# One completion signal per expert unit on TensorE instead of four

## The chip, the cores and the metric

One core of a Trainium2 chip runs the whole program. The metric is the device time of one execution in microseconds (us); the kernel before takes 595.32 us, the median of three executions (594.83 to 595.9). Engines are called PE (TensorE), DVE (VectorE), ACT (ScalarE), POOL (GpSimd) and SP (SyncE, which here only issues transfers).

## The reference

`x` is 32 blocks of 128 tokens with 128 features. The result is

- `x1 = x + attention(layernorm(x), ctx)`: 16 heads of 64, queries from the normalised rows, keys and values from `ctx`, a softmax per row, an output projection with a bias.
- `out = x1 + moe(layernorm(x1))`: each token picks the best 2 of 16 experts, weighted by a softmax of the two logits. An expert computes `gu = t @ Wgu + bgu`, whose even columns are `gate` and odd ones `up`; `gate = min(gate, 7)`, `up = clip(up, -7, 7)`, `h = (up + 1) * gate * sigmoid(1.702 * gate)`, and `h @ Wd + bd`.

## The kernel before

The kernel has two stages that overlap. In the first, 16 pairs of token blocks pass through attention, in 8 steps each. As each pair is done, its tokens are sorted by expert: POOL scatters each chosen token's row, with its weight and its destination, into a table in HBM (`places`) by an indirect DMA (line 814).

The second stage is the experts. The sorted rows are taken in 40 *blocks*. A block holds two tiles of 128 rows, each tile of one expert; from block 18 on, each third block, and the last one, hold one tile that is made of two halves of 64 rows (`tiles`, line 321). The blocks pass through a software pipeline of five stages. In *unit* q every engine works on several blocks at once:

- SP loads the rows of blocks ahead of time into 12 buffers.
- PE (lines 1617 to 1650) does four parts: it turns the rows of block q (`T`, line 1624), multiplies block q-1 by the gate and up weights (`GU`, lines 1631 to 1633), turns the inner rows of block q-3 (`HT`, line 1640), and multiplies block q-4 by the down weights (`D`, lines 1648 to 1649). Each part ends with its own semaphore update: `t_mm`, `gu_mm`, `ht_mm`, `d_mm`. Each product has a bias matmul (line 1591) and three f16 matmuls of high and low halves (lines 1384 to 1386). Ahead of every third GU, PE's sequencer loads a word that holds six expert numbers and takes it apart (`load_experts`, line 1596).
- ACT copies the turned rows of block q out of PSUM (`bT`, line 671, after `t_mm`), copies the high half of the turned inner rows of block q-3 (`hT` HI, line 677, after `ht_mm`), makes the sigmoid of block q-1 (`sig`, line 682, after DVE's `gate`), and, at the start of a unit, scales the outputs of block q-5 (`z`, line 663, after `d_mm`).
- DVE makes `glu` and `hidden` of block q-2 (lines 1349 and 1352), then `gate` and `up` of block q-1 out of PSUM (line 1360, after `gu_mm`), then the low half of the turned inner rows of block q-3 (`hT` LO, line 1365, after ACT's high half).
- POOL sends the output rows of block q-5 to HBM with one indirect DMA per tile (line 928). A send waits for `z`, and also for `t_mm` (first tile) or `gu_mm` (second tile), which only sets its place in time.

Each engine runs its instructions in the order written; a wait holds everything behind it on that engine. The order within a unit is that of the lists above, and `over_last` (line 298) sets how units lie beside the last attention steps: units 0 to 12 lie beside steps of the last two pairs, units 13 to 15 beside three pieces of DVE work that sort the remaining blocks (`table`), and units 16 to 44 alone. In a unit that lies beside a step, PE does the unit first and then the step; ACT does `z`, the step, then the rest of its unit; DVE and POOL do the step first.

PSUM has eight banks. For blocks up to 8 (`TWO`, line 337) there is one bank for turned inner rows, so HT of block v waits until DVE has made the low half of block v-1; from block 9 on there are two, and HT waits for block v-2.

When the last send has landed, SP loads the results back, DVE adds the two of each token to `x1`, and ACT's queue writes the output.

Of the kernel before, what the change touches and what calls it, by code (L numbers as in the profile page):

```python
# [30 lines left out]
P = 128  # L31
# [9 lines left out]
def xattn_moe_kernel(nc, x, ctx, W_qkv, W_out, b_out, Wg, bg, Wgu, bgu, Wd, bd, out):  # L41
# [32 lines left out]
    with es:  # L74
# [124 lines left out]
        best_ok best_at_ok choice_ok onehot_ok chosen_ok egap_ok  # L199
        place_ok next_ok slots_ok denom_ok wgt_ok wgt2_ok row_ok  # L200
        table_cols table_mm table_ok cleared
        t_mm t_ok gu_mm gate_ok up_ok sig_ok glu_ok h_ok ht_mm ht_hi ht_lo d_mm z_ok
        sum_ok fin_ok fin_sent""".split()
        s = {n: sem("s_" + n) for n in names}
        block_in = [sem(f"s_block_in{i}") for i in range(NBUF)]
# [303 lines left out]
        def _(act):  # L509
# [146 lines left out]

            def outputs(q, u, i):
                if block_live(q, 5):
                    wait(act, "d_mm", q - 4)
                    wait_sent(act, q - 5 - NZ)  # L660
                    n = tiles(q - 5)
                    for t in range(n):
                        nc.scalar.activation(z[:, (q - 5) % NZ, t, :], d_bank(q - 5)[:, t * P:(t + 1) * P], ACT.Copy,
                                             scale=rows_in[:, (q - 5) % NBUF, t, P:P + 1]).then_inc(s["z_ok"], 2 // n)

            def expert_steps(q, u, i):
                if block_live(q, 0):
                    wait(act, "t_mm", q + 1)
                    wait(act, "gu_mm", q - 1)
                    n = tiles(q)  # L670
                    nc.scalar.activation(bT[:, u % 2, 0:n].rearrange("p a b c -> p (a b c)"), t_bank(q)[:, 0:n * 256],
                                         ACT.Copy).then_inc(s["t_ok"], 1)
                if block_live(q, 3):
                    wait(act, "ht_mm", q - 2)
                    wait(act, "d_mm", q - 4)
                    n = tiles(q - 3) * P
                    nc.scalar.activation(hT[:, (u + 1) % 2, HI, 0:n], ht_bank(q - 3)[:, 0:n], ACT.Copy).then_inc(s["ht_hi"], 1)
                if block_live(q, 1):
                    wait(act, "gate_ok", q)
                    wait(act, "glu_ok", q - 2)  # L680
                    n = tiles(q - 1)
                    nc.scalar.activation(sig[:, (u + 1) % 2, 0:n], gate[:, (u + 1) % 2, 0:n], ACT.Sigmoid, scale=ALPHA).then_inc(s["sig_ok"], 1)
# [9 lines left out]
        def _(pool):  # L692
# [164 lines left out]
            def last_rows(p, r):  # L857

                unit = (p - PAIRS) * STEPS + r - 1
                for k, (q, row, c) in enumerate(LAST_ROWS.get((p, r), ())):  # L860
                    if k == 0:
                        wait(pool, "t_mm", unit + 1)
                    else:
                        wait(pool, "gu_mm", unit)
                    scatter(q, (row,), (c,))

            def adds_before(p):
# [51 lines left out]
            def send(q, u, i):  # L919
                if block_live(q, 5):  # L920
                    for t in range(tiles(q - 5)):
                        wait(pool, "z_ok", q * 2 - 9 + t if tiles(q - 5) == 2 else q * 2 - 8)
                        if t == 0:
                            wait(pool, "t_mm", min(q + 1, BPAIRS))
                        else:
                            wait(pool, "gu_mm", min(q, BPAIRS))
                        to = rows_in[:, (q - 5) % NBUF, t, P + 1:ROW].bitcast(U32)
                        nc.gpsimd.indirect_dma_start(  # L928
                            out=results, out_offset=bass.IndirectOffsetOnAxis(ap=to, axis=0),
                            in_=z[:, (q - 5) % NZ, t, :], in_offset=None,  # L930
                            bounds_check=2 * TOK - 1, oob_is_err=False).then_inc(z_sent[(q - 5) % NZ], 16)
# [5 lines left out]
        def _(dve):  # L937
# [406 lines left out]
            def expert_steps(q, u, i):  # L1344
                if block_live(q, 2):
                    wait(dve, "sig_ok", q - 1)
                    wait(dve, "h_ok", q - 2)
                    n = tiles(q - 2)
                    nc.vector.tensor_tensor(glu[:, 0:n, :], gate[:, u % 2, 0:n], sig[:, u % 2, 0:n], ALU.mult).then_inc(s["glu_ok"], 1)
                    wait(dve, "glu_ok", q - 1)  # L1350
                    wait(dve, "ht_mm", q - 3)
                    nc.vector.scalar_tensor_tensor(out=hidden[:, u % 2, 0:n], in0=up[:, u % 2, 0:n], scalar=1.0 - LIMIT,
                                                   in1=glu[:, 0:n, :], op0=ALU.max, op1=ALU.mult).then_inc(s["h_ok"], 1)
                if block_live(q, 1):
                    wait(dve, "gu_mm", q)
                    wait(dve, "h_ok", q - 2)
                    b, n = (u + 1) % 2, tiles(q - 1)
                    bank = gu_bank(q - 1)[:, :].rearrange("p (t c f) -> p t c f", t=2, c=2)
                    for c, (to, most, done) in enumerate(((gate, LIMIT, "gate_ok"), (up, 1.0 + LIMIT, "up_ok"))):
                        nc.vector.tensor_scalar(to[:, b, 0:n], bank[:, 0:n, c, :], scale_from[:, 5:6], most,  # L1360
                                                ALU.mult, ALU.min).then_inc(s[done], 1)
                if block_live(q, 3):
                    wait(dve, "ht_hi", q - 2)
                    n = tiles(q - 3) * P
                    nc.vector.tensor_tensor(hT[:, (u + 1) % 2, LO, 0:n], ht_bank(q - 3)[:, 0:n], hT[:, (u + 1) % 2, HI, 0:n],
                                            ALU.subtract).then_inc(s["ht_lo"], 1)

            over_last(nothing, step, expert_steps, table)

# [11 lines left out]
        def _(pe):  # L1381
# [233 lines left out]
                return ((0, P, first), (1, P, second)) if tiles(v) == 2 else ((0, P, second), (0, HALF, first))  # L1615

            def expert_steps(q, u, i):
                if block_live(q, 0):
                    pe.wait_ge(block_in[u], i * 32 + 32)
                    wait(pe, "t_ok", q if q <= FIRST else q - 1)  # L1620
                    for t in range(tiles(q)):
                        for h in range(2):
                            at = (2 * t + h) * P
                            last = nc.tensor.transpose(t_bank(q)[:, at:at + P], rows16[:, u, t, h * P:(h + 1) * P], ident16[:, :])  # L1624
                    last.then_inc(s["t_mm"], 1)
                if block_live(q, 1):
                    load_experts(q - 1)
                    wait(pe, "t_ok", q)
# [2 lines left out]
                    for t, rows, e in portions(q - 1):  # L1631
                        last = plus_bias(gu_bank(q - 1)[0:rows, t * 256:(t + 1) * 256], bT[:, b, t, HI, 0:rows], bT[:, b, t, LO, 0:rows],
                                         w_gu[:, HI, e, :], w_gu[:, LO, e, :], bias_gu[:, e, :])
                    last.then_inc(s["gu_mm"], 1)
                if block_live(q, 3):
                    v = q - 3
                    wait(pe, "h_ok", v + 1)
                    wait(pe, "ht_lo", v if v <= TWO else v - 1)
                    for t in range(tiles(v)):
                        last = nc.tensor.transpose(ht_bank(v)[:, t * P:(t + 1) * P], hidden[:, v % 2, t, :], ident[:, :])  # L1640
                    last.then_inc(s["ht_mm"], 1)
                if block_live(q, 4):
                    v = q - 4
                    wait(pe, "ht_lo", v + 1)
# [1 line left out]
                    for t, rows, e in portions(v):  # L1646
                        at = slice(t * P, t * P + rows)
                        last = plus_bias(d_bank(v)[0:rows, t * P:(t + 1) * P], hT[:, v % 2, HI, at], hT[:, v % 2, LO, at],
                                         w_d[:, HI, e, :], w_d[:, LO, e, :], bias_d[:, e, :])
                    last.then_inc(s["d_mm"], 1)  # L1650

            over_pairs(pe, step)
            over_last(expert_steps, step, nothing, table)
# [24 lines left out]
```

## Time and profile before

| | us |
|---|---|
| median of 3 executions | 595.32 |
| the profiled execution | 594.74 |
| its span, first to last instruction | 593.0 |
| PE, DVE, ACT, POOL busy | 521.6, 521.7, 482.2, 464.9 |
| T of block 0, T of block 39 (PE) | 449.89, 555.10 |
| last send of POOL starts | 569.91 |

The profiled execution is one of the program; 1.74 us of its time lie around the span. Times in the rows below are from the span's start. In a row of the timeline stand the start, the duration of all merged instructions together, the engine, the line of the kernel, the operation with its output and inputs, how many were merged, and, in brackets, how long the engine stood idle before it and what ended that.

### The profile page before, as it was taken

Reading aid. Unit: us, or ns where it says so; the run is one execution under the profiler, and the core shown is the slowest. Engines: PE = TensorE matmul, PEld = TensorE weight load, DVE = VectorE, ACT = ScalarE, POOL = GpSimd, SP = SyncE. Lnnn points to the kernel's source line nnn. Section 1 sums busy time; section 2 is a strip of 40 time slices with the busy share of each in tenths; the row PEclk is TensorE's granted clock in tenths of the full one; section 3 lists DMA queues with packets and bytes.
Section 4 is the critical chain, followed back from the end, with each engine's and each line's share of the span. In section 5 each row is a group of like instructions: output and inputs, shape, how many; then the busy total and the mean of one; then the engine's idle time right before and its main releaser. Section 6 shows DMA issues by size and latency. Waiting matters only on the chain.

```text
span 593.0 us, 20076 instructions
## 1 busy us (share of the span) xinstructions
PE 521.6 (88%) x6712; PEld 445.0 (75%) x6712; DVE 521.7 (88%) x1496; ACT 482.2 (81%) x1364; POOL 464.9 (78%) x567
## 2 busy tenths in 40 slices
PE   2998999999999999999999999999877777999800
PEld 0567899899999998989898899998765555666600
DVE  5779999999999999999999999999998879877616
ACT  0898999999999999999999999999966565766500
POOL 8985766789898988989898898988884577777730
PEclk9999999999999999999999999999989999999955
DMA  9793166129306374930762393075603232333139
GB/s 271 207 316 72 11 206 191 39 55 327 90 11 193 82 267 129 320 88 11 222 198 47 69 322 87 19 235 179 121 20 83 71 95 73 105 91 96 49 116 326
DMA packets 69703, 81.64 MB, mean 138 GB/s; under 512 B 8116, under 2 KB 47564, under 8 KB 69604
## 3 DMA queue, kind: packets, MB, share of 16 engines
q1 hardware_dynamic: 56244, 67.60, 39.2%
q0 software_dynamic: 4352, 8.47, 4.3%
q10 hardware_dynamic: 9008, 4.30, 2.7%
q8 instruction: 57, 0.93, 0.7%
q14 instruction: 42, 0.34, 0.2%
HBM read 18.82 MB, written 46.31 MB: 110 GB/s over the span
## 4 chain that ended last, share of the span: by engine, by line
PE 65%; DVE 16%; issue 7%; ACT 6%; DMA 4%; POOL 0%; SPq 0%; POOLq 0%; ACTq 0%; DVEq 0%
PE bank L1385 15%; PE bank L1384 15%; PE bank L1386 15%; PE bank L1502 8%; PE bank L1550 4%; PE bank L1591 3%; DMA ctx_sb<-results 2%; ACT probs L612 2%; DVE pT L1251 2%; DVE part_largest L960 2%; DVE qmax L1230 2%; DMA x_sb<-in_x_dram 1%; PE bank L1640 1%; DVE o_nat L1286 1%; PE bank L1624 1%
## 5 line engine op out<-in xcount | busy, mean ns | idle before, releaser
L612 ACT ACTIVATE probs<-bank,nbias 128x128 f32<-128x128 f32 x512 | 146.4, 369 | 4.2
L1251 DVE TENSOR_TENSOR pT<-bank,pT 128x512 f16<-128x512 f32 x128 | 87.4, 683 | 9.2 <-ACT pT L631 6.5
L928 POOL DMA_INDIRECT results<-z,stage x72 | 71.7, 995 | 21.8 <-issue 14.6
L1230 DVE TENSOR_REDUCE qmax<-bank 128x4 f32<-128x512 f32 x128 | 86.9, 679 | 0.6 <-PE bank L1386 0.6
L1385 PE MATMUL bank<-keys,q_pad 128*128 128x128 f16 x480 | 87.1, 220 | 0.0
L1386 PE MATMUL bank<-keys,q_pad 128*128 128x128 f16 x480 | 87.1, 220 | 0.0
L1384 PE MATMUL bank<-keys,q_pad 128*128 128x128 f16 x480 | 87.1, 220 | 0.0
L814 POOL DMA_INDIRECT places<-payload,slots x64 | 66.0, 1032 | 22.4 <-issue 9.4
L1502 PE MATMUL bank<-ident,probs 128*128 128x128 f32 x512 | 78.8, 277 | 3.7 <-DVE pT L1251 3.1
L631 ACT ACTIVATE pT<-bank 128x512 f16<-128x512 f32 x128 | 78.2, 611 | 4.3 <-PE bank L1502 3.9
L1384 PE MATMUL bank<-xT,w_qkv 128*128 128x256 f16 x256 | 69.9, 273 | 0.7 <-DVE xT L974 0.4
L1385 PE MATMUL bank<-xT,w_qkv 128*128 128x256 f16 x256 | 69.8, 273 | 0.0
L1386 PE MATMUL bank<-xT,w_qkv 128*128 128x256 f16 x256 | 69.8, 273 | 0.0
L773 POOL TENSOR_TENSOR keys<-qkf,zeros 128x512 f16<-128x512 f32 x45 | 57.4, 1276 | 9.2 <-ACT qkf L557 8.5
L1385 PE MATMUL bank<-v,pT 128*128 128x65 f16 x512 | 59.8, 193 | 0.0
L1384 PE MATMUL bank<-v,pT 128*128 128x65 f16 x512 | 59.7, 193 | 0.1
L1386 PE MATMUL bank<-v,pT 128*128 128x65 f16 x512 | 59.4, 193 | 0.0
L1502 PEld LDWEIGHTS bank<-ident,probs 128*128 128x128 f32 x512 | 54.2, 142 | 6.1 <-issue 5.1
L1550 PE MATMUL bank<-ident,o_nat 128*128 128x128 f32 x256 | 53.2, 290 | 4.5 <-DVE oT L1227 4.4
L776 POOL TENSOR_TENSOR keys<-qkf,keys 128x512 f16<-128x512 f32 x45 | 54.0, 1199 | 3.5
L1384 PEld LDWEIGHTS bank<-v,pT 128*128 128x128 f16 x512 | 48.9, 100 | 7.7 <-issue 0.3
L1286 DVE TENSOR_TENSOR o_nat<-bank,rsum 128x256 f32<-128x256 f32 x128 | 52.7, 412 | 0.8
(266 smaller groups left out, 1953.8 us busy)
## 6 DMA issues: line engine op xcount, KB each, us to landing
places<-z SPq DMA_DIRECT2D x8, 4160.0 KB, 14.7
q_pad<-q_nat SPq DMA_DIRECT2D x120, 128.0 KB, 2.4
stage<-places SPq DMA_DIRECT2D x64, 65.0 KB, 1.8
ctx_sb<-results SPq DMA_DIRECT2D x14, 256.0 KB, 4.6
ctx_sb<-in_ctx_dram ACTq DMA_DIRECT2D x4, 512.0 KB, 10.5
stage<-in_L_ffn_Wgu_dram SPq DMA_DIRECT2D x1, 2048.0 KB, 9.4
out_dram<-x_sb ACTq DMA_DIRECT2D x7, 256.0 KB, 5.7
stage<-in_L_xattn_W_qkv_dram SPq DMA_DIRECT2D x3, 512.0 KB, 6.3
```

Of the source, the lines that this page charges most:

```text
L612: last = nc.scalar.activation(probs[:, b, k, :], score_bank[b][:, k * P:(k + 1) * P], ACT.Exp, bias=nbias[:, b, k:k + 1], scale=exp_scale)
L631: nc.scalar.activation(pT[:, r % 2, HI, :], pt_bank[:, :], ACT.Copy).then_inc(s["pt_hi"], 1)
L814: nc.gpsimd.indirect_dma_start(out=places, out_offset=bass.IndirectOffsetOnAxis(ap=slots[:, q % 2, 2 * j + c:2 * j + c + 1], axis=0), in_= ...
L928: nc.gpsimd.indirect_dma_start(out=results, out_offset=bass.IndirectOffsetOnAxis(ap=to, axis=0), in_=z[:, (q - 5) % NZ, t, :], in_offset=None,
L1230: nc.vector.tensor_reduce(qmax[:, r % 2, :], score_bank[r % 2][:, :].rearrange("p (h k) -> p h k", h=4), AX.X, ALU.max).then_inc(s["qmax_o ...
L1251: nc.vector.tensor_tensor(pT[:, r % 2, LO, :], pt_bank[:, :], pT[:, r % 2, HI, :], ALU.subtract).then_inc(s["pt_lo"], 1)
L1286: nc.vector.tensor_tensor(o_nat[:, (r - 3) % 4, :].rearrange("p (h d) -> p h d", h=4), o_bank[:, 0:4 * (DH + 1)].rearrange("p (h w) -> p h ...
L1384: nc.tensor.matmul(dst, a_hi, b_hi, start=start, stop=False)
L1385: nc.tensor.matmul(dst, a_hi, b_lo, start=False, stop=False)
L1386: return nc.tensor.matmul(dst, a_lo, b_hi, start=False, stop=stop)
L1502: last = nc.tensor.transpose(pt_bank[:, k * P:(k + 1) * P], probs[:, r % 2, k, :], ident[:, :])
L1550: last = nc.tensor.transpose(ot_bank[:, at:at + P], o_nat[:, (r - 5) % 4, k * P:(k + 1) * P], ident[:, :])
```

## The change

PE's unit gets one semaphore, `stepped`, which its last matmul updates; the four older ones are gone. A wait for a part of unit q becomes a wait for the end of unit q (`stepped` at q+1), or, where the older wait named the unit before, for the end of that (`stepped` at q). HT moves from the third place of PE's unit to the first. On DVE the low half of `hT` moves ahead of `gate` and `up`. ACT's copies lose their second wait (`gu_mm`, `d_mm`), as the order of PE's units implies it. The two waits that pace POOL's scatters and sends change places in the same way: the first tile waits for the end of the unit before, the second for the end of this one.

```diff
 ACT
     def outputs(q, u, i):
-            wait(act, "d_mm", q - 4)
+            wait(act, "stepped", q)
     def expert_steps(q, u, i):
         if block_live(q, 0):
-            wait(act, "t_mm", q + 1)
-            wait(act, "gu_mm", q - 1)
+            wait(act, "stepped", q + 1)
             ... (bT of block q)
         if block_live(q, 3):
-            wait(act, "ht_mm", q - 2)
-            wait(act, "d_mm", q - 4)
+            wait(act, "stepped", q + 1)
             ... (hT HI of block q-3)
 POOL
     def last_rows(p, r):
             if k == 0:
-                wait(pool, "t_mm", unit + 1)
+                wait(pool, "stepped", unit)
             else:
-                wait(pool, "gu_mm", unit)
+                wait(pool, "stepped", unit + 1)
     def send(q, u, i):
                 if t == 0:
-                    wait(pool, "t_mm", min(q + 1, BPAIRS))
+                    wait(pool, "stepped", min(q, BPAIRS + STAGES - 1))
                 else:
-                    wait(pool, "gu_mm", min(q, BPAIRS))
+                    wait(pool, "stepped", min(q + 1, BPAIRS + STAGES - 1))
 DVE
     def expert_steps(q, u, i):
             ... (glu of block q-2)
-            wait(dve, "ht_mm", q - 3)
+            wait(dve, "stepped", q)
             ... (hidden of block q-2)
+        if block_live(q, 3):
+            ... (hT LO of block q-3, moved here)
         if block_live(q, 1):
-            wait(dve, "gu_mm", q)
+            wait(dve, "stepped", q + 1)
             ... (gate and up of block q-1)
-        if block_live(q, 3):
-            ... (hT LO of block q-3, was here)
 PE
     def expert_steps(q, u, i):
+        last = None
+        if block_live(q, 3):
+            ... (HT of block q-3, moved here, with its waits)
         if block_live(q, 0):
             ... (T of block q)
-            last.then_inc(s["t_mm"], 1)
         if block_live(q, 1):
             ... (GU of block q-1)
-            last.then_inc(s["gu_mm"], 1)
-        if block_live(q, 3):
-            ... (HT of block q-3, was here)
-            last.then_inc(s["ht_mm"], 1)
         if block_live(q, 4):
             ... (D of block q-4)
-            last.then_inc(s["d_mm"], 1)
+        if last is not None:
+            last.then_inc(s["stepped"], 1)
```

## Rows read from the trace of the kernel before

**Rows 1.** The page, part 1: busy time, share, instructions of each engine.

```profile
PE 521.6 (88%) x6712; PEld 445.0 (75%) x6712; DVE 521.7 (88%) x1496; ACT 482.2 (81%) x1364; POOL 464.9 (78%) x567
```

**Rows 2.** The chain that ended last, in order of time: start, duration, what.

```profile
563.84 0.38 ACT z L663
```

**Rows 3.** The page, part 5, POOL's sends: busy, mean ns, idle before them.

```profile
L928 POOL DMA_INDIRECT results<-z,stage x72 | 71.7, 995 | 21.8 <-issue 14.6
```

**Rows 4.** Timeline of POOL: first of the unbroken run, and last send.

```profile
468.37 1.07 POOL L814 DMA_INDIRECT places<-payload,slots  x1 [0.72 <-ACT z L663]
...
569.91 0.97 POOL L928 DMA_INDIRECT results<-z,stage  x1 [0.30 <-issue]
```

**Rows 5.** Timeline of PE: T of blocks 4, 12 and 39, and the last matmul.

```profile
460.87 0.33 PE L1624 MATMUL bank<-ident,stage 128*128 128x128 f16 x3
...
485.64 0.33 PE L1624 MATMUL bank<-ident,stage 128*128 128x128 f16 x3
...
555.10 0.27 PE L1624 MATMUL bank<-ident,stage 128*128 128x128 f16 x2
...
563.53 0.22 PE L1386 MATMUL bank<-w_d,hT 128*64 x1
```

**Rows 6.** Timeline of PE: unit 18 part by part, then a GU behind a register load.

```profile
501.91 0.23 PE L1591 MATMUL bank<-bias_d,ones 128*128 x1 [0.49 <-DVE hT L1365]
...
504.79 0.38 PE L1624 MATMUL bank<-ident,stage 128*128 128x128 f16 x4
505.11 0.28 PE L1591 MATMUL bank<-bias_gu,ones 128*128 x1
...
505.90 0.27 PE L1386 MATMUL bank<-ctx_sb,bT 128*128 x1
506.01 0.38 PE L1640 MATMUL bank<-ident,hidden 128*128 128x128 f32 x2
506.23 0.22 PE L1591 MATMUL bank<-bias_d,ones 128*128 x1
...
506.79 0.22 PE L1386 MATMUL bank<-w_d,hT 128*128 x1
...
507.94 0.28 PE L1591 MATMUL bank<-bias_gu,ones 128*128 x1 [0.69 <-DVE up L1360]
```

**Rows 7.** Timeline of ACT: copies and sigmoid, then bT of two one-tile blocks.

```profile
501.90 0.60 ACT L671 ACTIVATE bT<-bank 128x512 f16<-128x512 f16 x1
502.38 0.39 ACT L677 ACTIVATE hT<-bank 128x256 f16<-128x256 f32 x1
502.99 0.42 ACT L682 ACTIVATE sig<-gate 128x256 f32<-128x256 f32 x1 [0.22 <-DVE gate L1360]
...
517.62 0.38 ACT L671 ACTIVATE bT<-bank 128x256 f16<-128x256 f16 x1
...
524.85 0.38 ACT L671 ACTIVATE bT<-bank 128x256 f16<-128x256 f16 x1
```

**Rows 8.** Timeline of DVE: a unit's instructions, then a gate of one tile.

```profile
501.36 0.41 DVE L1365 TENSOR_TENSOR hT<-bank,hT 128x256 f16<-128x256 f32 x1
501.69 0.41 DVE L1349 TENSOR_TENSOR glu<-gate,sig 128x256 f32<-128x256 f32 x1
502.14 0.42 DVE L1352 SCALAR_TENSOR_TENSOR hidden<-up,glu 128x256 f32<-128x256 f32 x1
502.48 0.48 DVE L1360 TENSOR_SCALAR gate<-bank,scale_from 128x256 f32<-128x256 f32 x1
...
513.56 0.35 DVE L1360 TENSOR_SCALAR gate<-bank,scale_from 128x128 f32<-128x128 f32 x1 [0.28 <-PE bank L1386]
```

**Rows 9.** Windows: from:to, length, busy (instructions) per engine, granted PE clock, DMA.

```profile
432.00:433.00 1.00, 0.00 (x0) 0.00 (x0) 0.97 (x3) 0.35 (x1) 0.95 (x2) 1.00 0.19 67
...
435.00:436.00 1.00, 1.00 (x9) 0.54 (x9) 1.00 (x2) 0.50 (x1) 0.84 (x2) 0.50 0.00 0
...
444.00:448.00 4.00, 2.13 (x37) 1.87 (x32) 3.76 (x16) 3.19 (x11) 1.44 (x5) 1.00 0.15 35
```

More of the change, by code:

```diff
@@ L201, in xattn_moe_kernel @@
         table_cols table_mm table_ok cleared
-        t_mm t_ok gu_mm gate_ok up_ok sig_ok glu_ok h_ok ht_mm ht_hi ht_lo d_mm z_ok
+        stepped t_ok gate_ok up_ok sig_ok glu_ok h_ok ht_hi ht_lo z_ok
         sum_ok fin_ok fin_sent""".split()
@@ L1350, in expert_steps @@
                     wait(dve, "glu_ok", q - 1)
-                    wait(dve, "ht_mm", q - 3)
+                    wait(dve, "stepped", q)
                     nc.vector.scalar_tensor_tensor(out=hidden[:, u % 2, 0:n], in0=up[:, u % 2, 0:n], scalar=1.0 - LIMIT,
                                                    in1=glu[:, 0:n, :], op0=ALU.max, op1=ALU.mult).then_inc(s["h_ok"], 1)
+                if block_live(q, 3):
+                    wait(dve, "ht_hi", q - 2)
+                    n = tiles(q - 3) * P
+                    nc.vector.tensor_tensor(hT[:, (u + 1) % 2, LO, 0:n], ht_bank(q - 3)[:, 0:n], hT[:, (u + 1) % 2, HI, 0:n],
+                                            ALU.subtract).then_inc(s["ht_lo"], 1)
                 if block_live(q, 1):
-                    wait(dve, "gu_mm", q)
+                    wait(dve, "stepped", q + 1)
                     wait(dve, "h_ok", q - 2)
@@ L1361, in expert_steps @@
                                                 ALU.mult, ALU.min).then_inc(s[done], 1)
-                if block_live(q, 3):
[L1363 to L1366, printed above, removed]
             over_last(nothing, step, expert_steps, table)
@@ L1617, in expert_steps @@
             def expert_steps(q, u, i):
+                last = None
+                if block_live(q, 3):
+                    v = q - 3
+                    wait(pe, "h_ok", v + 1)
+                    wait(pe, "ht_lo", v if v <= TWO else v - 1)
+                    for t in range(tiles(v)):
+                        last = nc.tensor.transpose(ht_bank(v)[:, t * P:(t + 1) * P], hidden[:, v % 2, t, :], ident[:, :])
                 if block_live(q, 0):
@@ L1633, in expert_steps @@
                                          w_gu[:, HI, e, :], w_gu[:, LO, e, :], bias_gu[:, e, :])
-                    last.then_inc(s["gu_mm"], 1)
-                if block_live(q, 3):
[L1636 to L1640, printed above, removed]
-                    last.then_inc(s["ht_mm"], 1)
                 if block_live(q, 4):
```

## The prediction, written before the result was known

> **What bounds the kernel now.** I read the page first. Part 1 shows PE and DVE busy most of the span [rows 1], which says little, as the span has stages with different limits; the change touches only the expert units, from 449.89 us on. The chain of waits gives the end of that stage: the last `z` at 563.84 [rows 2], then sends, the loading of results and the final sums. The timeline of POOL tells more. From 468.37 on POOL issues one indirect DMA after another, to the last send at 569.91 [rows 4], and a send costs (71.7 + 21.8) / 72 = 1.30 us with the gap behind it [rows 3]; no gap in that run is a real wait. So POOL sets the end: its last send starts 569.91 - 563.84 = 6.07 us after the last `z`. PE, ACT and DVE together run ahead of it with that much to spare, and a slower PE unit shows in the time only once this lag is used up.
>
> The timelines of PE, ACT and DVE give the price of a unit. A full unit keeps PE 2.0 us: T 0.32 (504.79 to 505.11), GU 0.90 (to 506.01), HT 0.22 (to 506.23), D 0.56 to its last matmul's start and 0.22 to the end of that [rows 6]. Three blocks, one of them of one tile, take 524.85 - 517.62 = 7.23 us by ACT's `bT` [rows 7], and 21 blocks take 555.10 - 504.79 = 50.3 us on PE [rows 5, 6], 7.19 per three. PE is nearly the limit there. The rest is mostly the register load ahead of every third GU: 507.94 is 0.69 us later than PE was free [rows 6].
>
> **What goes.** Three of four updates per unit, 43 units. Across the update at the end of GU, HT starts at 506.01, 0.11 us after the last GU matmul at 505.90; inside GU eight matmuls start from 505.11 to 505.90, also 0.11 apart [rows 6]. An update costs PE nothing here that the rows can show; the bounds are 0 and, from rounding, 0.02 us each, 2.6 us in all, and I take 0, the value of the row itself. The dropped waits of ACT (`gu_mm`, `d_mm`) are implied by the order of PE's units; 0.
>
> **What is late next: every consumer.** The copies of T, of HT and the gate start at the end of D and no longer beside the rest of the unit, and PE, which needs their results in the next unit, has nothing between. Handovers, by the rows: DVE to ACT 0.03 (`gate` ends 502.96, `sig` at 502.99) [rows 7, 8], DVE to PE 0.14 (501.36 + 0.41 to 501.91) [rows 6, 8], PE to ACT 0.09 (563.53 + 0.22 to 563.84) [rows 2, 5]; ACT to DVE I take as 0.03, like its reverse. Two loops result.
>
> *One bank for turned inner rows, blocks up to 8.* HT of a block waits for the low half of the block before, which needs that block's HT, which is told of only at the end of its unit. From `stepped`: `bT` 0.48 to the next start (501.90 to 502.38), `hT` HI 0.39, handover 0.03 [rows 7], `hT` LO 0.41 [rows 8], to PE 0.14; then PE's whole unit, HT 0.22 + T 0.32 + GU 0.90 + D 0.78, and 0.09 to ACT. Sum 1.45 + 2.31 = 3.76 us per unit, with PE idle for 1.45 ahead of HT.
>
> *Two banks, blocks from 9.* Now HT waits for `hidden`. `gate` of block q-1 comes after the end of unit q and after `bT`, `hT` HI and `hT` LO; `sig`, `glu`, `hidden` follow, and HT of that block heads unit q+2. From `stepped`: 0.48 + 0.39 + 0.03, `hT` LO 0.33 to the next start (501.36 to 501.69), `gate` 0.48 + 0.03, `sig` 0.42 + 0.03, `glu` 0.45 to the next start, `hidden` 0.42, to PE 0.14: 3.20 us [rows 7, 8]; with PE's unit of 2.31 this makes 5.51 for two units, 2.76 each. The loop through `bT` and GU alone is shorter (0.60 + 0.14 + 0.90 + 0.78 + 0.09 = 2.51) and ACT's own work too, so this one decides.
>
> **The sum by stretches.**
> - Units 4 to 11, beside attention: 8 x 3.76 = 30.1, and three register loads, which now stand in the loop, 2.1. Attention's own small work on PE, ACT and DVE lies behind D and ahead of the next unit's copies in each engine's order; I allow 1.4 for what of it is not hidden. 33.6 against 485.64 - 460.87 = 24.8 [rows 5]: +8.8. Units 0 to 3, where HT and D begin: the chain up to `hidden`, 3.20, can show once or not at all; I take the middle, +1.6. Together +10.4, bounds +6 and +14.
> - Units 12 to 17: 6 x 2.76 = 16.6, a register load 0.7 (of two, the two-unit loop meets one), and three pieces of table work that DVE does ahead of `glu`, in both kernels. Before takes 504.79 - 485.64 = 19.2 [rows 5, 6], 0.8 per unit above the 2.4 of later units, which I give to the table and add in full: 16.6 + 0.7 + 4.8 = 22.1, +2.9, bounds 0 (it hides beside the new waits) and +5.
> - Units 18 to 38: over six units the two-unit loop runs three times, 16.5; one register load on it +0.7; the short blocks make `bT` 0.22 shorter (0.60 to 0.38 [rows 7]) and a gate 0.13 shorter [rows 8], and with six further such steps at 0.11 to 0.14 I estimate -1.0; halves of 64 rows cost PE some 0.3 more. 16.5 for six, 8.25 for three against 7.19: 7 x 1.06 = +7.4, bounds +5 and +10.5.
> - Units 39 to 43: the last D is fed by HT, HI and LO that each wait for a unit's end: one more handover chain than before, 1.45, and some idle, +2.0, bounds +0.5 and +3.
> - The last `z` then comes 22.7 us later. POOL's lag is gone: three blocks bring 5 sends, 6.5 us, in 8.25. Only the last blocks come close together; blocks 36 to 39 bring 6 sends, of which about 2.4 are left when the last `z` is made: 3.1 us in place of 6.07. So -3.0.
>
> Sum: +19.7. The profiled execution, 594.74 (593.0 of span and 1.74 around it), would become 614.4; the median lies 0.58 above it, so I predict 615.0.
>
> Moves at no cost: HT's place on PE alone changes nothing in PE's work; what it costs stands in the loops. `hT` LO ahead of `gate` makes D's operand 0.8 us earlier and the gate 0.33 later, and the gate is on the loop: included. POOL's first waits now ask for one unit less, its second ones for the end of a unit; behind them stand only further sends, and POOL has time to spare. SP's queue isn't changed; its loads wait for sends of 12 blocks before and come with a unit in hand.
>
> **Rivals.**
> 1. *POOL goes on setting the end.* If units cost less than I think, under 6.07 us in all, or 0.15 per unit, the time stays at 595. For it speaks the unbroken run of POOL; against it that a whole handover chain of 1.45 us is laid bare in each of the early units. 4%.
> 2. *The updates cost PE time, and their loss pays.* If each took the 0.02 that rounding allows, PE would gain 2.6 us. POOL's run would still be 101.5 us long, so only its start counts: the first seven units would be ready 0.4 us sooner, and the scatter at 468.37, which waited 0.72 [rows 4] and now asks for one unit less, could come up to 0.72 sooner. 595.3 - 1.1, 594.2. It decides if the consumers' waits cost under 0.02 per unit. 2%. The Trainium skill (TensorE: Matmul & The Clock Gate, "The cost: per-tile semaphore tail") says that updates by matmuls are written one after the other, at some 26 ns each, so that one on the last matmul saves that for each left out; by its figure three per unit in 43 units are 3.4 us, an estimate, and the time 591.9. The rows above show no such price on PE's path.
> 3. *PE's clock falls.* PE stood still from 432 to 433, and around it, and then ran at 0.50 of its clock at 435 [rows 9], which is the lower level of 1.2 GHz. At 444 to 448, with PE busy for 2.13 of 4, it stayed at 1.00. In the loop of the early units PE is busy 2.2 of 3.8 us and idle for 1.45 at a time, near the second. If it fell nevertheless and stayed low in units 4 to 11, PE's part would double: 8 x 2.2 = 17.6 on top of the forecast, 632.6. 6%.
>
> **How the numbers follow.** The forecast, slower by the laid-bare chains, has 88%, and with rival 3 slower has 94%. Its own range comes from the stretch bounds: the low ends add to +11.5 - 3 = +8.5, the high ones to +32.5 - 3 = +29.5, 604 to 625; I raise the upper end to 627 for a fall of the clock that lasts only a unit or two. 604 to 627 holds about 8 in 10; rivals 1 and 2, and the whole of rival 3, are left out. What a measurement can tell from no change is 0.2%, 1.2 us; rival 1 is within it (4%), rival 2 and whatever else ends faster 2%.
>
> **What would show it.** PE's idle time ahead of HT rises from almost none to about 1.5 us a unit between 460 and 495, put down to DVE's `hT`, and later to `hidden`. The time of three blocks by `bT` goes from 7.2 to 8.2 or more. POOL's sends show gaps above 0.30 us. The last `z` comes near 586.5 and the last send 3 us after it. The prediction is wrong if POOL's sends still run without gaps, if GU and not HT is what PE waits for in the early units, if the clock falls there, or if the loss lies in one stretch alone.

## The result, and the profile of the changed kernel

The changed kernel takes 620.87 us, the median of eight executions (619.4 to 623.07); the kernel before, run beside it, takes 595.38 us (594.4 to 596.21). The ratio is 1.043, with a 95% interval of 1.0411 to 1.045: 25.5 us slower. The prediction said 615.0, with a range of 604 to 627. The direction and the main mechanism held, and the time lies in the range; the size was 5.9 us short of the median, and the sections below find where.

The profiled execution of the changed kernel took 621.58 us, with a span of 619.8 (before: 594.74 and 593.0). It is 0.7 us above its median, and that of before 0.6 below, so the sums below come to more than the 25.5 us of the medians. Its page, parts 1 and 5, with the rows that answer to [rows 1] and [rows 3]:

```profile
PE 531.1 (86%) x6712; PEld 450.6 (73%) x6712; DVE 524.9 (85%) x1496; ACT 483.2 (78%) x1364; POOL 464.1 (75%) x567
...
L926 POOL DMA_INDIRECT results<-z,stage x72 | 71.0, 986 | 43.9 <-ACT z L663 16.3
```

No engine has a different number of instructions, and DVE, ACT and POOL are busy within 3.2 us of before. So 26.8 us of span were added, and for these three engines nearly all of it is idle time. (PE's extra 9.5 us of busy time are one of the surprises below.) A POOL send costs the same, but the idle time ahead of the sends has doubled, from 21.8 to 43.9 us, and the largest part of it (16.3) was ended by ACT's `z`, not by POOL's own issue.

The waits of the expert stage say which handovers were laid bare. First the changed kernel, from 449 to 600 us (engine, line, tile; what it waited for; us in total, times, longest):

```profile
DVE hT L1355 <- ACT hT L675: 37.2, 33, 4.1
ACT sig L680 <- DVE gate L1363: 35.6, 39, 1.8
ACT bT L670 <- PE bank L1384: 26.8, 28, 2.9
...
PEld bank L1622 <- DVE hidden L1350: 16.4, 21, 2.1
...
PE bank L1622 <- DVE hT L1355: 11.7, 8, 1.9
```

Then the kernel before, from 449 to 575:

```profile
ACT sig L682 <- DVE gate L1360: 18.7, 15, 2.3
...
DVE hT L1365 <- ACT hT L677: 3.8, 10, 1.3
```

L1622 is HT of the changed kernel, now at the head of the unit. It waits eight times for DVE's low half, in units 4 to 11, for 11.7 / 8 = 1.46 us each; the prediction's chain of `bT`, `hT` HI and LO was 1.45. Four of the eight are 1.50 or 1.51, the chain as forecast; the others lie from 0.87 to 1.91, as work of attention stands among the copies, so that the mean comes this close is in part luck. From unit 12 on it waits for `hidden` instead. ACT's `sig` now waits for DVE's `gate` in 39 units, not in 15, and LO for HI in 33, not in 10: copies that lay beside PE's work now run one after the other behind the end of the unit.

The timeline of PE, for the stretches of the sum. T is L1629 here; its rows of blocks 4, 12, 18 and 39 answer to [rows 5] and [rows 6]. The other rows are an HT of the one-bank loop, two GU matmuls at a time when the clock had fallen, the join of GU and D where no update stands any more, an HT of the two-bank loop, and one late unit:

```profile
463.18 0.39 PE L1629 MATMUL bank<-ident,stage 128*128 128x128 f16 x4
...
465.28 0.42 PE L1383 MATMUL bank<-ctx_sb,bT 128*128 x1
465.49 0.42 PE L1384 MATMUL bank<-ctx_sb,bT 128*128 x1
...
472.14 0.41 PE L1622 MATMUL bank<-ident,hidden 128*128 128x128 f32 x2 [1.51 <-DVE hT L1355]
...
500.67 0.39 PE L1629 MATMUL bank<-ident,stage 128*128 128x128 f16 x4
...
516.20 0.44 PE L1622 MATMUL bank<-ident,hidden 128*128 128x128 f32 x2 [1.42 <-DVE hidden L1350]
...
522.88 0.33 PE L1629 MATMUL bank<-ident,stage 128*128 128x128 f16 x3
...
551.91 0.28 PE L1589 MATMUL bank<-bias_gu,ones 128*128 x1 [0.39 <-ACT bT L670]
...
552.78 0.27 PE L1384 MATMUL bank<-ctx_sb,bT 128*128 x1
552.89 0.23 PE L1589 MATMUL bank<-bias_d,ones 128*128 x1
...
553.62 0.22 PE L1384 MATMUL bank<-w_d,hT 128*128 x1
...
554.72 0.28 PE L1589 MATMUL bank<-bias_gu,ones 128*128 x1 [0.62 <-ACT bT L670]
...
582.65 0.28 PE L1629 MATMUL bank<-ident,stage 128*128 128x128 f16 x2
```

At the end of the stage, ACT's last `z` (timeline of ACT) and POOL's sends (timeline of POOL):

```profile
593.54 0.37 ACT L663 ACTIVATE z<-bank,stage 128x128 f32<-128x128 f32 x1 [1.49 <-issue]
```

```profile
574.02 0.97 POOL L926 DMA_INDIRECT results<-z,stage  x1 [1.98 <-ACT z L663]
...
596.46 0.97 POOL L926 DMA_INDIRECT results<-z,stage  x1 [0.30 <-issue]
```

The last send comes 596.46 - 593.54 = 2.92 us after the last `z`, not 6.07 [rows 2, 4]: POOL's lag is gone, as forecast, and PE's units set the end. By stretches, from the starts of T:

| stretch | before | after | measured | forecast |
|---|---|---|---|---|
| start of T of block 0 | 449.89 | 450.40 | +0.5 | 0 |
| units 0 to 3 | 10.98 | 12.78 | +1.8 | +1.6 |
| units 4 to 11 | 24.77 | 37.49 | **+12.7** | +8.8 |
| units 12 to 17 | 19.15 | 22.21 | +3.1 | +2.9 |
| units 18 to 38 | 50.31 | 59.77 | +9.5 | +7.4 |
| T of block 39 to last `z` | 8.74 | 10.89 | +2.2 | +2.0 |
| last `z` to last send | 6.07 | 2.92 | -3.2 | -3.0 |

The measured column adds to 26.6, the shift of the last send. Most of the miss is 3.9 us in units 4 to 11, then 2.1 in units 18 to 38.

The windows of the changed kernel show what the waits alone don't (from:to, length, busy and instructions of PE, PEld, DVE, ACT, POOL, granted PE clock, DMA share, GB/s):

```profile
462.00:463.00 1.00, 0.07 (x1) 0.10 (x2) 0.97 (x3) 0.00 (x0) 0.00 (x0) 1.00 0.32 78
...
464.00:465.00 1.00, 0.97 (x5) 0.72 (x6) 0.97 (x4) 0.00 (x0) 0.00 (x0) 0.53 0.29 72
465.00:466.00 1.00, 1.00 (x8) 0.75 (x7) 0.28 (x1) 0.00 (x0) 0.74 (x1) 0.50 0.30 68
...
463.00:503.00 40.00, 26.56 (x215) 19.64 (x216) 21.38 (x69) 16.89 (x49) 20.67 (x24) 0.83 0.23 61
```

The same 40 us in the kernel before:

```profile
463.00:503.00 40.00, 31.11 (x306) 22.13 (x304) 33.00 (x123) 22.80 (x69) 29.38 (x33) 1.00 0.28 78
```

Behind the pause ahead of HT, PE's granted clock fell to 0.50, the level of 1.2 GHz, and the GU matmuls stand 0.21 us apart (465.28 to 465.49) instead of 0.11 [rows 6]. The mean over 40 us is 0.83, against 1.00 before. This was the third rival. The prediction priced it in full, at 17.6 us, and allowed 2 us at the upper end of its range for a fall of a unit or two; in its sum it stood at nothing. It came in part.

### The profile page after: what moved, and what is told of

Same layout as the page of the kernel before. It is cut to its first block, busy times and chain, and to the rows that moved or that the text cites. A ratio compares the mean times of both kernels' runs of the same rounds, so it can differ in the third digit from the quotient of the medians.

```text
span 619.8 us, 20001 instructions
## 1 busy us (share of the span) xinstructions
PE 531.1 (86%) x6712; PEld 450.6 (73%) x6712; DVE 524.9 (85%) x1496; ACT 483.2 (78%) x1364; POOL 464.1 (75%) x567
## 4 chain that ended last, share of the span: by engine, by line
PE 65%; DVE 12%; ACT 10%; issue 8%; DMA 3%; ACTq 2%; POOLq 0%; POOL 0%; SPq 0%; DVEq 0%
PE bank L1383 16%; PE bank L1382 16%; PE bank L1384 15%; PE bank L1500 7%; PE bank L1548 4%; PE bank L1589 3%; DMA ctx_sb<-results 2%; ACT probs L612 2%; ACT bT L670 2%; ACTq L511 1%; DVE pT L1249 1%; PE bank L1622 1%; DVE qmax L1228 1%; ACT pT L631 1%; DVE gate L1363 1%
## 5 line engine op out<-in xcount | busy, mean ns | idle before, releaser
L926 POOL DMA_INDIRECT results<-z,stage x72 | 71.0, 986 | 43.9 <-ACT z L663 16.3
L1383 PE MATMUL bank<-v,pT 128*128 128x65 f16 x512 | 60.4, 194 | 0.0
L1382 PE MATMUL bank<-v,pT 128*128 128x65 f16 x512 | 60.4, 194 | 0.1
L1384 PE MATMUL bank<-v,pT 128*128 128x65 f16 x512 | 60.1, 194 | 0.0
```

Of the source, the lines that this page charges most:

```text
L926: nc.gpsimd.indirect_dma_start(out=results, out_offset=bass.IndirectOffsetOnAxis(ap=to, axis=0), in_=z[:, (q - 5) % NZ, t, :], in_offset=None,
L1382: nc.tensor.matmul(dst, a_hi, b_hi, start=start, stop=False)
L1383: nc.tensor.matmul(dst, a_hi, b_lo, start=False, stop=False)
L1384: return nc.tensor.matmul(dst, a_lo, b_hi, start=False, stop=stop)
```

## The experiments

In each, `...` stands for lines left out. All ratios are against the kernel before, run on the same chip beside it (medians 595.35 to 595.60). The stretches are those of the table.

### The order of the work with four updates

HT at the head of PE's unit and LO ahead of `gate`, as in the changed kernel, but with the four updates and the waits of before.

```diff
 PE    def expert_steps(q, u, i):
+          if block_live(q, 3):          # HT, now first
+              ...
+              last.then_inc(s["ht_mm"], 1)
           if block_live(q, 0):          # T
...
-          if block_live(q, 3):          # HT, was third
-              ...
 DVE      hidden
+         hT LO
          gate, up
-         hT LO
```

> The two moves alone: inner rows turned at the head of PE's unit and the low half of hT ahead of the gate on DVE, with the four updates and the old waits. If the late signal makes the loss (my theory), the loops through the end of a unit are gone: HT still waits for `hidden` at the head, where it had T and GU to cover it, so I expect 597 to 604. If the moves themselves make the loss (rival), it stays above 612.

600.25 us, 1.0077 [1.0051, 1.0102]. Units 4 to 11 take 31.33, units 18 to 38 take 51.02, little more than before. So the new order costs 4.7 us by itself, and what the merged update adds to it is 620.87 - 600.25 = 20.6 us. The clock fell here too (0.83 from 463 to 503), as HT at the head waits for LO here as well, so the 4.7 us hold a share of the clock that no run separates.

### One update with the old order

The changed kernel with HT in the third place again and LO behind `gate` and `up`.

```diff
 PE    def expert_steps(q, u, i):
-          HT
           T
           GU
+          HT
           D
 DVE      hidden
-         hT LO
          gate, up
+         hT LO
```

> One update at the end of the unit, but HT in its old third place and the low half of hT behind gate and up. Theory: the chain from the end of a unit to HT now lies beside T and GU (1.22 us) and the two-block loop falls below 2.5 us; what stays is the loop through bT and GU, 0.60 + 0.14 + 0.90 + 0.78 + 0.09 = 2.51 us a unit plus the register load, about 7.8 for three blocks against 8.5 in the changed kernel, and 3.4 instead of 3.76 in units 4 to 11: 604 to 611. If only the signals count and not the place of HT: 618 to 622.

609.38 us, 1.0219 [1.0196, 1.0242]. Units 4 to 11 take 29.87, and units 18 to 38 take 58.66, which is nearly the 59.77 of the changed kernel. The late update by itself costs 14 us, 8.4 of it in units 18 to 38; HT at the head is what makes it dear in the early ones, since T and GU then no longer lie beside the wait for LO. The time is as expected, but two of its terms were short: a unit of 4 to 11 takes 29.87 / 8 = 3.7 us where 3.4 was expected, and three late blocks 58.66 / 7 = 8.4 where it was 7.8. The kernel's waits, from 449 to 600:

```profile
ACT bT L670 <- PE bank L1384: 49.2, 36, 2.7
...
PE bank L1623 <- ACT bT L670: 9.5, 13, 1.1
...
PE bank L1589 <- ACT bT L670: 8.1, 14, 0.8
```

ACT's `bT` waits for D, the last part of the unit, in 36 units, and PE then waits for `bT` 27 times (L1623 is T, L1589 the bias matmul of GU).

### The four combinations at one update

Two more kernels fill in the square: HT first with LO last, and HT third with LO first. Their edits are each one half of the one above.

```diff
 DVE      hidden                  # HT stays first on PE
-         hT LO
          gate, up
+         hT LO
```

> One update at the end, HT at the head, but the low half of hT behind gate and up as before. With e2 (609.4) and the changed kernel (620.9) this makes three corners of a square of the two moves. Theory: in units 4 to 11 the loop grows, as gate and up (0.8 us) now stand ahead of the low half that HT waits for: 3.76 + 0.8 = 4.5 us a unit, +6; from unit 12 on the two-block loop loses 0.33 of 5.51, 0.17 a unit in 27 units, -4.5, and a little more where units interlock: 616 to 626. Rival: the low half's place doesn't matter, 620 to 622, which lies inside; the stretches must tell, the early one longer and the late one shorter.

618.46 us, 1.0395 [1.0368, 1.0422]. Units 4 to 11: 38.33; units 18 to 38: 56.41.

```diff
 PE    def expert_steps(q, u, i):  # LO stays ahead of gate on DVE
-          HT
           T
           GU
+          HT
           D
```

> One update at the end, HT in its old third place, the low half of hT ahead of the gate. Theory: HT's chain lies beside T and GU; the low half earlier helps D, the gate later makes `hidden` later by 0.33. Near e2, a little above it in the late units: 606 to 614. Rival (the low half ahead of the gate is what costs, wherever HT stands): above 616.

615.63 us, 1.0334 [1.0312, 1.0357], 1.6 us above what was expected. Units 4 to 11: 33.87, against 29.87 with LO last; units 18 to 38: 58.70, the same.

| one update | LO behind `gate` | LO ahead of `gate` |
|---|---|---|
| HT third | 609.4 | 615.6 |
| HT first | 618.5 | 620.9 |

HT at the head costs 9 us with LO last, 5 us with LO first. LO ahead of `gate` costs 6.2 and 2.4; it pays in no row. With HT first the early units gain 0.8 from it and units 18 to 38 lose 3.4: `gate`, which comes 0.33 later behind LO [rows 8], is on the two-bank loop, which takes two units, and 0.33 x 21 / 2 = 3.5. The order that the prediction gave for `gate` ("the gate is on the loop: included") holds there, and the clock was 1.00 in these units of both kernels. In units 4 to 11 it was not: its mean there is 0.82 in the changed kernel, 0.82 and 0.85 in the last two, 0.89 with the old order, and 0.78 with four updates in the new order. Differences between early units therefore hold some of the clock's price beside that of the order.

### Two updates

The changed kernel with its new order, and one more update, `turned`, at the end of T. `bT`, HI and `hidden` wait for that. `gate`, `z` and POOL wait for the same ends of units as in the changed kernel; their counts are one lower, as the first unit, which has T alone, updates only `turned`.

```diff
 PE            T
+              last.then_inc(s["turned"], 1)
               GU, D
 ACT  bT:
-     wait(act, "stepped", q + 1)
+     wait(act, "turned", q + 1)
+     wait(act, "stepped", q - 1)
 ACT  hT HI:   (the same)
 DVE  hidden:
-     wait(dve, "stepped", q)
+     wait(dve, "turned", q)
 DVE  gate:
-     wait(dve, "stepped", q + 1)
+     wait(dve, "stepped", q)
...
```

> The changed kernel with a second update, at the end of T, that bT, the high half of hT and `hidden` wait for; gate, up, z and POOL still wait for the end of the unit. Theory: both copies then run beside GU and D, the loop for one bank (1.45 + 2.31) is gone and the two-block loop loses 0.48 + 0.39 + 0.03 + 0.33: 5.51 - 1.23 = 4.28 for two units, less than PE's own work, so 597 to 604. If the gate's lateness is what counts: above 612.

602.81 us, 1.0118 [1.009, 1.0147]. Units 4 to 11: 32.03; units 18 to 38: 51.06. T of blocks 4 and 12 on PE:

```profile
461.66 0.39 PE L1631 MATMUL bank<-ident,stage 128*128 128x128 f16 x4
...
493.69 0.39 PE L1631 MATMUL bank<-ident,stage 128*128 128x128 f16 x4
```

One update more gives back 18 of the 20.6 us, with the order of the work kept. So most of the cost lies in where the update stands, not in how many there are.

### The clock held up in units 5 to 11

The changed kernel with six matmuls of 512 columns, whose result nothing uses, at the head of each of these units.

```diff
 PE    def expert_steps(q, u, i):
           last = None
+          if 5 <= q <= 11:
+              for k in range(6):
+                  nc.tensor.matmul(ot_bank[:, :], ones16[:, :], w_qkv[:, HI, 0:512], start=True, stop=True)
           if block_live(q, 3):
```

> The changed kernel with six extra matmuls of 512 columns at the head of each of units 5 to 11, into a bank that is free there, while PE waits for the low half of hT; nothing uses their result. In the changed kernel the granted clock falls in several places between 460 and 510 us. If that makes the part of the loss beyond my chain sums (12.7 us in units 4 to 11, where I had 8.8), the clock stays at 1.00 in units 5 to 11 and the time falls by 2 to 4 us, to 617 to 619. If the clock costs nothing on the chain, the time stays at 621 or grows by what the extra matmuls overrun.

618.38 us, 1.0374 [1.0353, 1.0395]: 2.5 us less than the changed kernel, with more work. The window of the same 40 us:

```profile
463.00:503.00 40.00, 33.67 (x275) 20.80 (x273) 23.40 (x80) 18.52 (x54) 23.39 (x27) 1.00 0.23 65
```

The clock is 1.00 throughout, and units 4 to 11 take 34.23 in place of 37.49. The difference, 3.3 us, is what the fallen clock cost in the profiled execution, and the sum of the prediction for these units, 33.6, is then short by only 0.6. Of the 3.3, 0.9 lie in unit 4 (5.34 us and 4.46), ahead of the first of the extra matmuls: there one execution had the lower clock and the other not. The medians, 2.5 us apart, are the better price for the whole. The six matmuls take 1.46 us in a unit and may hold HT back where its wait is shorter, so the loop itself may cost a little less than it does here. They don't bring the matmuls behind them closer together: in units 5 to 11 the eight of GU start within 0.77 to 0.93 us, as in the changed kernel where its clock was 1.00 (0.77 to 0.93).

The ten executions of the changed kernel on record say the same of the clock: five with a mean of 0.963 to 0.969 took 619.4 to 621.2 us, and five with 0.954 to 0.958 took 621.4 to 623.3, the profiled one among them.

### Was POOL the limit before, and PE nearly?

The forecast rests on the reading that POOL's run of DMAs set the end of the kernel before. Two kernels test that on the kernel before. In the first, POOL leaves out the second-tile sends of blocks 18 to 38, 14 of 72; those rows of the output stage are set to zero by one early transfer instead.

```diff
 POOL  if block_live(q, 5):
-          for t in range(tiles(q - 5)):
+          for t in range(1 if q - 5 >= FIRST else tiles(q - 5)):
...
```

> The kernel before without the send of the second tile of blocks 18 to 38 (14 sends of 72 left out, so these rows of the output are missing; the rows they would fill are set to zero by one early transfer from SP). POOL's work after block 18 falls by 14 x 1.28 = 18 us, all else stays. If POOL's run sets the end, the last send comes right behind the last z, at about 564.5 instead of 569.9, and the time falls by 4 to 6 us, to 590 to 591. If it doesn't, the time stays at 595.

591.28 us, 0.9931 [0.9915, 0.9946]. Its POOL, at the end:

```profile
562.12 0.97 POOL L933 DMA_INDIRECT results<-z,stage  x1 [1.79 <-ACT z L666]
...
566.09 0.97 POOL L933 DMA_INDIRECT results<-z,stage  x1 [0.30 <-issue]
```

The last `z` came at 564.47, 0.6 later than before, and still the time fell by 4.2 us: POOL's sends did set the end, and the lag behind `z` shrank to 1.62. POOL now waits for `z` (the 1.79).

In the second, one scatter is moved into the gap ahead of the unbroken run, and the two behind it move up by a unit.

```diff
 LAST_ROWS = {
-    (16, 5): ((14, 0, 0),), (16, 6): ((14, 0, 1),), (16, 7): ((14, 1, 0),), (17, 0): ((14, 1, 1),),
+    (16, 5): ((14, 0, 0), (14, 0, 1)), (16, 6): ((14, 1, 0),), (16, 7): ((14, 1, 1),),
```

> The kernel before with one scatter of the last token blocks moved ahead by a unit, into a time in which POOL was idle (before 465.9), and the two behind it moved up by a unit each. POOL's unbroken run then has one instruction fewer. If that run sets the end: -1.28 us, 594.1 (0.998). If not: 595.4.

594.16 us, 0.9971 [0.9948, 0.9994]. POOL of this kernel, where the run begins:

```profile
465.24 0.97 POOL L814 DMA_INDIRECT places<-payload,slots  x1 [0.30 <-issue]
...
468.56 1.07 POOL L814 DMA_INDIRECT places<-payload,slots  x1 [0.73 <-ACT z L663]
469.94 1.13 POOL L928 DMA_INDIRECT results<-z,stage  x1 [0.30 <-DVE payload L1326]
```

The scatter at 465.24 stands where POOL had only small arithmetic, the first send is where it was (469.75 before), and with one DMA less in the run the last send comes at 568.82, 1.1 us sooner than [rows 4]. This version beats both kernels, by a little: 1.3 us, with the interval's near end at 0.06%, so it is only just clear of noise.

For PE, matmuls of 512 columns were put ahead of T in units 16 to 38 of the kernel before, one, three and four a unit; their results are overwritten.

```diff
 PE    def expert_steps(q, u, i):
+          if 16 <= q <= 38:
+              wait(pe, "t_ok", q if q <= FIRST else q - 1)
+              for k in range(1):        # 3 and 4 in the other two
+                  nc.tensor.matmul(t_bank(q)..., ones16[:, :], w_qkv[:, HI, 0:512], start=True, stop=True)
           if block_live(q, 0):
```

> The kernel before with one extra matmul of 512 columns (some 0.22 us) at the head of PE's units 16 to 38, result unused: PE gets 23 x 0.22 = 5 us more work. If POOL's run of sends sets the end and PE has 6.07 us to spare (my reading), the last z comes up to 5 us later and the time stays within 1 us of 595.5. If PE's units set the end, it grows by 4 to 5 us, to 600.

One a unit: 595.47 us, 0.9999 [0.9989, 1.0009], as expected. But the last `z` moved by only 0.2 us, where 5 us of matmuls were added.

> The same with three extra matmuls a unit, 15 us of work on PE. The reading with POOL: about 6 us, less 3 us of sends that come late in any case, are hidden, and the time grows by 9 to 13 us, to 604 to 609. If PE's units set the end: 15 us, 610.

Three a unit: 595.91 us, 1.001 [0.9999, 1.0021], and the expectation missed by 8 us. The last `z` moved by 1.25 us. PE's timeline of this kernel, a D with extra matmuls ahead of its unit, and then that of the kernel before, the same D:

```profile
522.21 0.82 PE L1621 MATMUL bank<-w_qkv,ones 128*128 128x512 f16 x3
522.87 0.39 PE L1628 MATMUL bank<-ident,stage 128*128 128x128 f16 x4
...
524.18 0.22 PE L1591 MATMUL bank<-bias_d,ones 128*128 x1
524.24 0.22 PE L1384 MATMUL bank<-w_d,hT 128*128 x1
...
524.57 0.22 PE L1386 MATMUL bank<-w_d,hT 128*128 x1
```

```profile
523.50 0.22 PE L1591 MATMUL bank<-bias_d,ones 128*128 x1
...
524.08 0.22 PE L1386 MATMUL bank<-w_d,hT 128*128 x1
```

The three matmuls take 522.87 - 522.21 = 0.66 us of PE, 23 x 0.66 = 15.2 us in all, but the eight matmuls of D that follow in the unit start within 0.39 us instead of 0.58. Over units 18 to 38 the median falls from 0.61 to 0.39 for D and from 0.85 to 0.76 for GU. PE's idle time falls as well, from 4.1 to 0.5 us between 501 and 556. So some 4 of the 15 us filled gaps that the profile shows as idle, and some 10 went between matmuls of a PE that it shows as busy.

> As with three extra matmuls a unit, but four. With three the last z moved by 1.25 us only, as the other matmuls moved closer together; four bring PE's array to 1.76 + 0.86 = 2.6 us a full unit against the 2.4 it has, so the last z comes 3 to 6 us later. POOL reading: the last send moves by less than half of that, and the time by 0 to 2 us. If the last z sets the end: 3 to 6 us, 598.5 to 601.5.

Four a unit: 599.65 us, 1.0087 [1.0069, 1.0105]; the last `z` moved by 5.4 us and the last send by 3.5, so the lag shrank from 6.07 to 4.17. The expectation that POOL would hide nearly all of it missed. POOL's timeline of this kernel shows why 3.5 of 5.4 came through while the lag was not used up:

```profile
541.21 0.98 POOL L928 DMA_INDIRECT results<-z,stage  x1 [0.55 <-PE bank L1628]
...
544.24 0.97 POOL L928 DMA_INDIRECT results<-z,stage  x1 [0.78 <-PE bank L1628]
...
552.38 0.97 POOL L928 DMA_INDIRECT results<-z,stage  x1 [1.54 <-PE bank L1628]
...
560.53 0.97 POOL L928 DMA_INDIRECT results<-z,stage  x1 [1.54 <-PE bank L1628]
```

L1628 is T of this kernel. A block's first send waits for its `z` and for T of the unit (`t_mm`); from 541 on, well ahead of the last `z`, POOL came to wait, and T was the later of the two. The parts of these gaps above 0.30, with two that the profile puts down to POOL itself, add to 4.0 us. In the kernel before, the send that answers to the one at 560.53 starts at 557.14, 4.2 us after T of block 38 (552.94); here it starts 1.1 us after it (559.42). So at that place PE had some 3 us to spare, and not the 6.07 by which the last `z` leads the last send.

### LO ahead of the gate, in the kernel before

The DVE half of the first experiment alone.

```diff
 DVE      hidden
+         hT LO
          gate, up
-         hT LO
```

> The kernel before with the low half of hT ahead of gate and up on DVE, and nothing else; four updates, HT in its third place. Both moves together took 4.7 us with four updates. Theory: most of it is HT at the head, which waits for `hidden` without cover and delays the first units and so POOL's start; the low half alone puts HT's copy chain ahead of the gate in units 4 to 11: 595 to 598.5. If the low half made the loss: 599 to 601.

598.43 us, 1.0056 [1.0041, 1.0072], at the upper edge of what was expected. Units 4 to 11 take 28.29, 3.5 more than before, at a mean clock of 0.94, so a part of this is the clock's. Its waits from 449 to 600:

```profile
ACT sig L682 <- DVE gate L1365: 43.8, 40, 2.6
...
DVE hT L1357 <- ACT hT L677: 12.9, 22, 2.2
```

`gate` now stands behind LO, LO behind ACT's HI, and HI behind HT, PE's third part, so `sig` waits for `gate` in 40 units, not in 15, with all four updates in place. Of the 4.7 us that the new order costs at four updates, 3.0 are this move of DVE and the rest, 1.7, is left for HT on PE, if the two add.

## Why the prediction was right, and where its steps were not

**The mechanism held.** One late update lays bare the chains of copies. Two updates with the same order are 18 us faster; four are 20.6 us faster. HT waits where the prediction put its waits: for LO in exactly units 4 to 11, 1.46 us in the mean against 1.45, and for `hidden` later.

**Units 4 to 11: the term that was mis-sized.** Forecast +8.8, measured +12.7. The clock was taken as staying at 1.00 in the forecast, from a window with PE busy 2.13 of 4 us [rows 9], with its fall as a rival that costs 17.6 us or nothing. It fell, for parts of several units, and cost 3.3 us there in the profiled execution and 2.5 us between the medians, as the run with the clock held shows. That run leaves 34.23 against 33.6, so the loop itself and the 1.4 allowed for attention's small work were nearly right. "If the clock falls there" was named as a sign that the prediction is wrong, and in this step it was.

**Units 18 to 38: GU and D were sized too short, and the loop called shorter counts too.** Forecast +7.4, measured +9.5, 8.54 us for three blocks in place of 8.25. The prediction let the loop through `hidden` decide and set the one through `bT` and GU at 2.51. The waits of these units, from 522.88 to 582.65 in the changed kernel:

```profile
PEld bank L1622 <- DVE hidden L1350: 5.5, 10, 0.7
...
PE bank L1589 <- ACT bT L670: 5.8, 12, 0.6
```

GU waits for `bT` in 12 of 21 units, and `hidden` holds HT in about as many. The `bT` between two GUs, from ACT's timeline:

```profile
553.88 0.60 ACT L670 ACTIVATE bT<-bank 128x512 f16<-128x512 f16 x1 [0.73 <-PE bank L1384]
```

From the GU at 551.91 to the next at 554.72 it is 2.81 us: 1.71 to the last D matmul (553.62) where 0.90 + 0.56 was used, 0.26 to `bT` at 553.88 where 0.31 was, and 0.84 from there to GU where 0.74 was. The durations of GU and D came from [rows 6], a single unit, and a short one: its eight GU matmuls start within 0.79 us and its eight of D within 0.56, where the medians of units 18 to 38 in the kernel before are 0.85 and 0.61. In the changed kernel they are 0.85 and 0.66, and from GU's first matmul to D's last it is 1.63 us in the median where 0.90 + 0.56 = 1.46 was used. With 0.17 more for PE's unit, the prediction's own sum for six units is 16.5 + 3 x 0.17 = 17.0, or 8.5 for three, which is what was measured. So the size of these two terms is enough for the miss. Still, the loop through `hidden` doesn't decide alone, as the prediction had it: GU's waits for `bT` show the other one, 2.81 us in the unit above. How the two share the time, no run separates.

**Units 0 to 3, 12 to 17, the tail and POOL's lag** came within 0.2 us of their terms, the lag term of -3.0 included, and some of that is luck. The +1.6 of units 0 to 3 was the middle between a chain that shows once and one that doesn't show; +1.8 was measured, and units 0 to 3 take nearly as long with four updates in the new order (12.45 us against 12.78), and 11.28 with one update and HT third, so it is HT's place that costs there. In units 12 to 17 the clock fell to 0.92 in the mean, which the term of +2.9 had not allowed for. The start of the stage moved by 0.5 us, which the sum had at nothing.

**POOL as the bound before** is borne out: with 14 sends less the time fell by 4.2 us though the last `z` came later, and with one DMA taken out of the run it fell by 1.3. Two sentences beside it were wrong. "PE is nearly the limit there": PE took 15 us more of matmuls in units 16 to 38 and the last `z` moved by 1.25. And a slower PE shows "only once this lag is used up": with four extra matmuls a unit 3.5 us came through with 4.17 us of lag left, as sends in the middle of POOL's run came to wait for PE. The forecast rested on neither, since the late units' loss was worked out from chains of waits, and was far more than the lag.

**The dropped updates at no gain** fits. Their number does not: the prediction has three fewer in each of 43 units, 129, but the kernel before makes 4 x 40 = 160 updates and the changed one 44, which is 116 fewer, and its bound of 2.6 us becomes 2.3. GU's last matmul to D's first, with no update between, is 552.78 to 552.89, 0.11 us, as it was with one [rows 6]. By the Trainium skill (TensorE: Matmul & The Clock Gate, "The cost: per-tile semaphore tail"), whose 26 ns for an update are those of matmuls packed as tiles into the array, 116 fewer would have been worth some 3.0 us, an estimate; the rows on PE's path show none of it, and as the loss is eight times as large, no run here measures it alone.

**The moves**, booked at no cost of their own, cost 4.7 us with four updates, and with one update HT at the head costs 5 to 9 us. The prediction had these inside the loops, where they add up rightly for the kernel as a whole, but it did not say that the order and the update each cost something alone: 14 us of the 25.5 come with the update in the old order, and the rest only with the moves.

## What to carry to other kernels

A semaphore update at the end of a group of work is late for everyone who needs an earlier part of the group: work out the loop from that end through the copies and back to the first instruction that needs them, and compare it with the group's own time. One update more, where the first consumers' data are ready, gave back 18 of 20.6 us. When a change makes TensorE pause in each round, price its clock for the busy part of the round too. Take the duration of a part from the median of many units, not from one.

## What was not expected of the hardware

- **The clock fell with pauses of about 1.5 us.** Before, it stayed at 1.00 from 463 to 503 with PE busy 31.11 of 40 us. In the changed kernel PE was busy for 26.56 of these 40 us, stood still for 0.87 to 1.91 us at a time ahead of HT, and ran at 0.50 after several of these pauses but not after all, 0.83 in the mean. With matmuls of no use in the pauses it stayed at 1.00.
- **More than half of PE's extra busy time is the clock.** At the lower level a GU matmul takes 0.42 us in the profile instead of 0.27. PE's busy time went up by 9.5 us with the same 6712 matmuls: by 5.5 in units 4 to 17, where the clock fell (34.88 to 40.34). But 2.7 came in units 18 to 38 (46.67 to 49.35), where the clock was 1.00 in both kernels; D's matmuls stand further apart there (the next point), and the busy time counts the whole stretch that overlapping matmuls cover.
- **Matmuls in a busy stretch can move closer.** With three matmuls of 512 columns ahead, D's eight start within 0.39 us in the median of units 18 to 38; in the kernel before within 0.61, in the changed kernel within 0.66. So a PE that the profile shows as busy held some 10 us of room in 23 units. What brings the matmuls closer, no run shows by itself.
